# By query tiles, quads in pairs, loads by blocks and bias rows, fillers on ones, and a new order of all engines

## What was changed

Queries are made by query tile, 8 groups of 128 columns where there were 4 of 256, and the first tile's need only two tiles of x. A unit of tile 0 holds two quads (`EACH`) in the same four banks: its maxima, scores, exponentials, masks and sums take 4 steps instead of 8. One transpose serves the maxima of two quads in both tiles, and q is changed by `less`, a column of -1 and 0. Wq and Wk are loaded as four blocks of 256 KB each and Wv as two halves, each contiguous per partition, ordered with x; the biases bv and bo come as 128 equal rows laid out by the host. The fillers multiply a tile of ones, which DVE sets, and are 12 and 1 instead of 13, 3 and 3. Tile 1 has four buffers of probabilities instead of three. The orders of the four engines and all PSUM banks are new.

```diff
-SEGS = (((0, 0, 0, P), (1, P, DIAG, P - DIAG)),
+SEGS = (((0, DIAG, 0, P), (1, 0, DIAG, P - DIAG)),
         ((0, 0, 0, P), (1, P, 0, P), (2, 2 * P, 0, P), (3, 3 * P, DIAG, P - DIAG)))
 SCOLS = (P + DIAG, 3 * P + DIAG)
-HOME = (2 * P, 3 * P + DIAG)
+EACH = (2, 1)
+STEPS = tuple(QUADS // n for n in EACH)
...
-PROBS = (2, 3)
-XT_BANK = 4
-FIRST_FILL = (13, 3, 3)
-FILL_BANK = 3
+PROBS = (2, 4)
+FIRST_FILL = (12, 1)
+FILL_BANK = 7
...
+    'XXXXqkqkkkqqvkmvkqvqqkXkqqXvvqvQQrvKQsqKQKKvKMkKkkkMuKqKkVVwVqmqQkqkVQQkQqmKQKVVvQwVVMKvrKRvvQQMVVVS'
+    'VvvsvRvMSVVVrVmSSursKQQsQQuMUuUoKwRoKoSoKUSMUxMUgORUSgSdgUUddOdOOggdxdgdggggeedfdeeggeffeddfeeeeffff'
+    'efff')
...
-            sp.dma_start(wk0_sb[:], wk0).then_inc(wk0_loaded, 16)
-            sp.dma_start(wq0_sb[:], wq0).then_inc(wq0_loaded, 16)
+            def load_qk(dst, src, loaded, n):
+                sp.dma_start(dst[:, n, :], src[n]).then_inc(loaded[n], 16)
+
+            def load_v(half):
+                sp.dma_start(wv_sb[:, half, :, :], wv[half]).then_inc(wv_loaded[half], 16)
+
+            load_x(0)
+            load_x(1)
             sp.dma_start(columns[:], cols).then_inc(cols_loaded, 16)
-            sp.dma_start(wv_sb[:], wv).then_inc(wv_loaded, 16)
-            sp.dma_start(bv_sb[:], bv.partition_broadcast(P)).then_inc(bv_loaded, 16)
-            for dst, src in ((wk_sb, wk), (wq_sb, wq)):
-                sp.dma_start(dst[:], src).then_inc(wqk_loaded, 16)
+            load_qk(wk_sb, wk, wk_loaded, 0)
+            load_qk(wq_sb, wq, wq_loaded, 0)
+            load_v(0)
+            sp.dma_start(bv_sb[:], bv).then_inc(bv_loaded, 16)
+            load_qk(wk_sb, wk, wk_loaded, 1)
+            load_qk(wq_sb, wq, wq_loaded, 1)
+            load_x(2)
+            load_x(3)
+            load_v(1)
+            for n in range(2, BLOCKS):
+                load_qk(wk_sb, wk, wk_loaded, n)
+                load_qk(wq_sb, wq, wq_loaded, n)
...
-            sp.dma_start(bo_sb[:], bo.partition_broadcast(P)).then_inc(bo_loaded, 16)
+            sp.dma_start(bo_sb[:], bo).then_inc(bo_loaded, 16)
...
+            def queries(qt, blk):
+                if qt == blk == 0:
+                    v.wait_ge(cols_loaded, 16)
+                v.wait_ge(q_ps[qt], blk + 1)
                 for e, rows in enumerate(("even", "odd")):
-                    dve.tensor_scalar(q_sb[:, 2 * blk + e, :], unit_bank(("q", blk))[:, 0:LQ], col(rows), col(f"q{e}{blk}"),
-                                      ALU.mult, ALU.add).then_inc(q_ready, 1)
+                    dve.tensor_scalar(q_sb[:, 2 * blk + e, queries_of(qt)], place(("q", qt, blk), 0, P), col(rows),
+                                      col(f"q{e}{blk}"), ALU.mult, ALU.add).then_inc(q_ready[qt], 1)
 
             def maxima(qt, t):
-                if t == 0:
+                if qt == t == 0:
                     v.wait_ge(mask_ready, 2)
                     v.wait_ge(mx_ready, 2)
-                blk, e = divmod(t, 2)
-                wait(v, row_ps[qt], t - 1)
+                wait(v, row_ps[qt], (t if qt == 0 else t // 2) - 1)
                 v.wait_ge(max_ps[qt], t + 1)
                 lo = (LQ, 0)[qt]
                 for g in range(QH):
-                    part = ps[:, BANKS[("max", qt, t)][g], 0:L - lo]
-                    at = 32 * g + HD * (1 - e)
-                    dve.tensor_tensor_reduce(out=part, in0=part, in1=future[:, lo:L], scale=1.0, scalar=NEG,
-                                             op0=ALU.add, op1=ALU.max,
-                                             accum_out=mx[e][:, qt, at:at + 1]).then_inc(max_ready[qt], 1)
+                    for i in range(EACH[qt]):
+                        part = place(("max", qt, t), g, EACH[qt] * (L - lo))[:, (L - lo) * i:(L - lo) * (i + 1)]
+                        blk, e = divmod(EACH[qt] * t + i, 2)
+                        at = 32 * g + HD * (1 - e)
+                        dve.tensor_tensor_reduce(out=part, in0=part, in1=future[:, lo:L], scale=1.0, scalar=NEG,
+                                                 op0=ALU.add, op1=ALU.max,
+                                                 accum_out=mx[blk % 2][:, qt, at:at + 1]).then_inc(max_ready[qt], 1)
 
             def less_max(qt, t):
-                v.wait_ge(row_ps[qt], t + 1)
-                v.wait_ge(q_ready, t + 1)
-                part = q_sb[:, t, queries_of(qt)]
-                dve.tensor_tensor(part, part, unit_bank(("row", qt, t))[:, 0:P], ALU.subtract).then_inc(row_ready[qt], 1)
+
+                for i in range(EACH[qt]):
+                    blk, e = divmod(EACH[qt] * t + i, 2)
+                    v.wait_ge(row_ps[qt], blk + 1)
+                    part = q_sb[:, 2 * blk + e, queries_of(qt)]
+                    dve.scalar_tensor_tensor(out=part, in0=place(("row", qt, blk), 0, P), scalar=col(f"less{e}"), in1=part,
+                                             op0=ALU.mult, op1=ALU.add).then_inc(row_ready[qt], 1)
 
...
             def keep_busy(n):
 
-                for _ in range(n):
-                    mm(ps[:, FILL_BANK, 0:P], ident[:], ident[:], start=True, stop=True)
+                for _ in range(FIRST_FILL[n]):
+                    mm(ps[:, FILL_BANK, 0:P], ones[:], ones[:], start=True, stop=True)
 
             def x_transposed(n):
+                if n == 0:
+                    pe.wait_ge(ident_ready, 2)
                 pe.wait_ge(xn_ready, n + 1)
+                open_place(("x", n))
                 for c in range(NC):
-                    i = nc.tensor.transpose(ps[:, XT_BANK + n, P * c:P * c + P], xa[:, n, P * c:P * c + P], ident[:])
+                    i = nc.tensor.transpose(place(("x", n), 0, D)[:, P * c:P * c + P], xa[:, n, P * c:P * c + P], ident[:])
                 i.then_inc(xT_ps, 1)
 
-            def qk_weight(first, rest, n, c):
-                return rest[:, c, P * (n - 1):P * n] if n else first[:, c, :]
-
-            def queries(n, c):
+            def queries(qt, n, c):
                 if c == 0:
-                    open_bank(("q", n))
-                    if n == 0:
-                        pe.wait_ge(wq0_loaded, 16)
-                        pe.wait_ge(xT_ready, NT)
-                    else:
-                        pe.wait_ge(wqk_loaded, 32)
-                i = mm(unit_bank(("q", n))[:, 0:LQ], qk_weight(wq0_sb, wq_sb, n, c), xT[:, c, SHARE - 1::SHARE],
+                    pe.wait_ge(wq_loaded[n], 16)
+                    pe.wait_ge(xT_ready, 2 * qt + 2)
+                    open_place(("q", qt, n))
+                i = mm(place(("q", qt, n), 0, P), wq_sb[:, n, P * c:P * c + P], xT[:, c, LQ * qt + SHARE - 1:LQ * (qt + 1):SHARE],
                        start=(c == 0), stop=(c == NC - 1))
                 if c == NC - 1:
-                    i.then_inc(q_ps, 1)
+                    i.then_inc(q_ps[qt], 1)
 
             def keys(half, n, c):
                 if c == 0:
-                    open_bank(("kK"[half], n))
-                    if n:
-                        pe.wait_ge(wqk_loaded, 32)
-                    else:
-                        pe.wait_ge(wk0_loaded, 16)
+                    pe.wait_ge(wk_loaded[n], 16)
                     pe.wait_ge(xT_ready, 2 * half + 2)
-                i = mm(unit_bank(("kK"[half], n))[:, 0:LQ], qk_weight(wk0_sb, wk_sb, n, c), xT[:, c, LQ * half:LQ * half + LQ],
+                    open_place(("k", half, n))
...
+            def max_rows(qt, blk):
+                open_place(("row", qt, blk))
+                pe.wait_ge(max_ready[qt], 2 * QH * (blk + 1))
+                nc.tensor.transpose(place(("row", qt, blk), 0, P), mx[blk % 2][:, qt, :], ident[:]).then_inc(row_ps[qt], 1)
+
+            def score(qt, t):
+                open_place(("score", qt, t))
+                pe.wait_ge(row_ready[qt], EACH[qt] * (t + 1))
+                for i in range(EACH[qt]):
+                    quad = EACH[qt] * t + i
+                    for kb, at, lo, cols in SEGS[qt]:
+                        at += SCOLS[qt] * i
+                        for g in range(QH):
+                            rows = slice(32 * g, 32 * g + 32)
+                            mul = mm(place(("score", qt, t), g, at + cols)[:, at:], k_sb[rows, quad, P * kb:P * kb + P],
+                                     q_sb[rows, quad, P * qt + lo:P * qt + P], start=True, stop=True, tile_position=(32 * g, 0))
+                mul.then_inc(scores_ready[qt], 1)
...
-            pe.wait_ge(ident_ready, 2)
-            for n in range(NT - 1):
-                keep_busy(FIRST_FILL[n])
-                x_transposed(n)
-            for c in range(NC // 2):
-                keys(0, 0, c)
-            x_transposed(NT - 1)
-            for c in range(NC // 2, NC):
-                keys(0, 0, c)
-            for c in range(NC):
-                queries(0, c)
+            work = {"fill": keep_busy, "x": x_transposed, "k": keys, "q": queries, "v": value, "max": max_unit,
+                    "row": max_rows, "score": score, "sums": weighted_sums, "wsum": weight_sums,
```

(166 more changed lines are left out.)

305 lines of the change are left out of this document (116 added, 189 removed), and 7 rows, old and new, of the table PE_BANKS.

## The computation

```python
x = x + _L0_attn_ref(_layernorm(x), Wq, bq, Wk, bk, Wv, bv, Wo, bo)
#   q, k, v = xn @ W.T + b, split in 32 heads of 16
#   scores = q k^T / 4, causal; att = softmax(scores); out = (att v) @ Wo.T + bo
x = x + _L0_ffn_ref(_layernorm(x), w_gate, w_up, w_down)
#   _bitlinear(x, w): s = mean(|w|); x @ (round(clip(w / (s + 1e-5), -1, 1)) * s).T
#   out = _bitlinear(_bitlinear(x, w_gate) * _bitlinear(x, w_up), w_down)
```

## The kernel as it stood

| | before |
|---|---|
| median of 3 runs | 136.23 us (135.82 to 154.92) |
| the profiled execution | 135.83 us |
| its span, slowest core (cores 133.0 to 133.9 us) | 133.9 us |
| TensorE busy | 126.1 us (94%), 1574 matmuls |
| TensorE weight loads | 94.9 us (71%) |
| DVE busy | 79.1 us (59%) |
| ScalarE busy | 79.0 us (59%) |
| GpSimd busy | 57.1 us (43%) |
| chain of waits | PE 88%; DMA 4%; DVE 3%; issue 1%; ACT 1%; SPq 1% |
| DMA | 15.54 MB, granted clock of TensorE 1.0 (core 5) |

### Its profile

How to read it: one execution, slowest core, us unless ns; L and a number is a source line. 1 busy time by engine, 2 the same in 40 slices (tenths; PEclk the granted TensorE clock), 3 DMA queues, 4 the chain that set the end, 5 groups by cost and what they waited for, 6 DMA issues and landing times.

```text
span 133.9 us, 4024 instructions; the slowest of 8 cores (133.0 to 133.9 us)
## 1 busy us (share of the span) xinstructions
PE 126.1 (94%) x1574; PEld 94.9 (71%) x1574; DVE 79.1 (59%) x257; ACT 79.0 (59%) x138; POOL 57.1 (43%) x115
## 2 busy tenths in 40 slices
PE   5959999999999999999999998999999999999991
PEld 5957856778777777857555384696999665899970
DVE  0772266890864488568889786986556645222222
ACT  4024334469679959993974965975888206245510
POOL 7522000000778093892755419613298127341510
PEclk9999999999999999999999999999999999999999
DMA  4899999999988995000000000000000000000004
GB/s 135 177 317 279 317 339 334 317 264 283 347 230 234 352 291 191 23 0 5 0 2 5 0 5 0 5 0 5 0 5 5 0 5 0 0 5 0 2 5 157
DMA packets 5602, 15.54 MB, mean 116 GB/s; under 512 B 624, under 2 KB 880, under 8 KB 5456
## 3 DMA queue, kind: packets, MB, share of 16 engines
q1 hardware_dynamic: 5584, 15.28, 37.1%
HBM read 14.76 MB, written 0.52 MB: 114 GB/s over the span
## 4 chain that ended last, share of the span: by engine, by line
PE 88%; DMA 4%; DVE 3%; issue 1%; ACT 1%; SPq 1%
PE ps L856 15%; PE ps L777 12%; PE ps L766 11%; PE ps L790 11%; PE ps L805 10%; PE ps L818 7%; PE ps L869 7%; PE ps L753 6%; PE ps L835 5%; DMA xa<-in_xk 4%; PE ps L797 2%; DVE stats L658 1%; PE ps L843 1%; PE ps L739 1%; ACT probs L461 1%
## 5 line engine op out<-in xcount | busy, mean ns | idle before, releaser
L560 DVE CUSTOM_DVE_ANT_0 ps<-ps,future 128x256 f32<-128x256 f32 (+1 forms) x64 | 33.8, 591 | 9.1 <-PE ps L790 9.1
L461 ACT ACTIVATE probs<-ps 128x384 f32<-128x384 f32 (+1 forms) x32 | 21.0, 701 | 11.3 <-PE ps L805 11.1
L394 POOL TENSOR_SCALAR_AFFINE_SELECT probs<-probs 128x128 f32<-128x128 f32 (+1 forms) x48 | 15.2, 339 | 19.1 <-ACT probs L461 19.0
L777 PE MATMUL ps<-wv_sb,xT 128*128 128x256 f32 x64 | 18.4, 395 | 0.0
L766 PE MATMUL ps<-xT,wk_sb 128*128 128x256 f32 x64 | 17.9, 389 | 0.0
L409 POOL TENSOR_SCALAR wg_sb<-wg_sb,winv 128x688 f32<-128x688 f32 x8 | 6.7, 839 | 23.3 <-DVE winv L616 23.3
L805 PEld LDWEIGHTS ps<-q_sb,k_sb 32*128 32x128 f32 x384 | 12.2, 185 | 5.6 <-issue 4.2
L790 PE MATMUL ps<-k_sb,q_sb 32*128 32x256 f32 (+1 forms) x128 | 14.8, 531 | 0.9 <-issue 0.7
L805 PE MATMUL ps<-q_sb,k_sb 32*128 32x128 f32 (+1 forms) x384 | 14.3, 278 | 0.9 <-DVE q_sb L568 0.5
L777 PEld LDWEIGHTS ps<-wv_sb,xT 128*128 128x128 f32 x64 | 11.3, 189 | 3.8 <-issue 1.8
L766 PEld LDWEIGHTS ps<-xT,wk_sb 128*128 128x128 f32 x64 | 11.0, 191 | 3.2 <-issue 1.4
(11 more groups left out here) (82 smaller groups left out, 245.3 us busy)
## 6 DMA issues: line engine op xcount, KB each, us to landing
wg_sb<-in_wg SPq DMA_DIRECT2D x4, 688.0 KB, 18.3
wu_sb<-in_wu SPq DMA_DIRECT2D x4, 688.0 KB, 25.7
wd_sb<-in_wd SPq DMA_DIRECT2D x5, 512.0 KB, 15.7
xa<-in_xk SPq DMA_DIRECT2D x4, 256.0 KB, 4.4
wv_sb<-in_wv SPq DMA_DIRECT2D x1, 1024.0 KB, 9.6
wo_sb<-in_wo SPq DMA_DIRECT2D x1, 1024.0 KB, 27.6
wk_sb<-in_wk SPq DMA_DIRECT2D x1, 768.0 KB, 12.2
wq_sb<-in_wq SPq DMA_DIRECT2D x1, 768.0 KB, 13.9
```

What stands on the lines that cost most here:

```text
L394: pool.affine_select(out=part, in_=part, compare_op=ALU.is_ge, fill=0.0, base=SHARE - 1, pattern=[[0, part.shape[1]], [SHARE, DIAG]], chan ...
L461: act.activation(probs[qt][t % PROBS[qt]][:, 2 * n:2 * n + 2, 0:SCOLS[qt]], ps[:, bank:bank + 2, 0:SCOLS[qt]], ACT.Exp, scale=HD ** -0.5). ...
L560: dve.tensor_tensor_reduce(out=part, in0=part, in1=future[:, lo:L], scale=1.0, scalar=NEG, op0=ALU.add, op1=ALU.max, accum_out=mx[e][:, qt ...
L777: i = mm(unit_bank(("vV"[late], n))[:, 0:HF], xT[:, c, at:at + P], wv_sb[:, c, HF * half:HF * (half + 1)], start=(c == 0), stop=(c == NC - 1))
```

## On the chip

Faster: a run takes 3.8% less time than it did.

The changed kernel takes 130.83 us (median of 4 runs) against 136.02 us before (4 runs): ratio 0.962, 95% interval 0.959 to 0.965. Faster, by 5.2 us.

The account below looks back on a forecast made before the run. The prediction took TensorE to bound the kernel and summed opening -1.4, row maxima -1.1, queries +2.5 and pairs with small stalls -0.8 to -0.8 us, from 136.2 to 135.4 us, with 132.6 to 137.6 us in 8 of 10.

Parts of the forecast that it names:

- the first product earlier: Opening: with only tiles 0 and 1 and two weight blocks needed first, projections begin some 2.0 us earlier.
- transposes of tile 2 now in the dense part: Opening: tile 2's transposes, 0.66 us, move inside the dense part, leaving a net gain of about 1.4 us.
- 8 row transposes fewer: Row maxima: two quads share one transpose, 8 instead of 16; half of their 2.3 us in the chain, -1.1 us.
- queries in halves: Query projections: 16 products of 256 columns become 32 of 128, at a price of +2.5 us.
- quads in pairs, and small waits: Paired quads save ScalarE and GpSimd fixed costs and some TensorE waits; with the small stalls, -0.8 us.
- the opening: Start of the kernel: second weight block lands near 8.9 us, projections begin 2.0 us earlier, net about -1.4 us.
- That TensorE bounds the kernel: Whole kernel: TensorE runs nearly without a gap from 10.91 to 131.2 us, 120 us of its own work.
- The price of the queries: Query projections: 353 ns per 128-column pair in the fillers, 11.3 us for 32 against 8.0 us, taken as +2.5 us.
- The strongest way to the other side: Late loads stall TensorE by 2 us early and queries cost the full 3.3 us, giving 138.2 us.

## Afterwards

### Why the prediction was wrong

The forecast was 135.4 us within 132.6 to 137.6, a gain of 0.8 us. The gain was 5.2 us. The main cause is that TensorE changes less often between whole-array, row-tiled and column-tiled matmuls, since the first query tile's maxima, scores and sums run in pairs of quads: 32 stretches of one kind where there were 44, an estimated 3.9 of the 5.1 us in the spans. With one whole-array product moved in between the two quads of 10 of the 12 pairs, and no other difference, the cores at full clock took 133.2 us against 128.45, which is what the kernel took before (133.5).

The start times give nearly the same size without that run. From the first product on, the tiled matmuls take 38.5 us before and 36.9 us after from start to start, 1.06 us of the latter in one wait; the whole-array matmuls next to them lose 4.7 us over their usual pace before and 3.6 us after. Together that is 3.7 us.

| term | predicted | measured | from |
|---|---|---|---|
| the first product earlier | -2.0 | -1.4 | mean of 8 cores, 10.28 to 8.88 us |
| transposes of tile 2 now in the dense part | +0.66 | +0.4 | 4 more at 109 ns |
| 8 row transposes fewer | -1.1 | -0.5 | changed kernel with each row transpose issued twice, +0.55 |
| queries in halves | +2.5 | 0.0 | kernel before with its queries in halves, ratio 1.0007 |
| quads in pairs, and small waits | -0.8 | -3.9 | estimate: 12 stretches fewer at 0.32 us, the price of a split without its longer waits |
| the rest, waits above all | none | +0.3 | difference; gaps over 125 ns are about 2.8 us before and 3.5 us after in the slowest cores |
| sum, in the spans | -0.8 | -5.1 | 133.6 to 128.5 us |

Between forecast and measurement lie 4.3 us. The pairs were put 3.1 us too low and the queries 2.5 us too dear; the opening, the row transposes and the rest take 1.3 us of that back. The new orders of the engines and the fourth buffer of probabilities were not taken out by themselves: of them the table shows only the +0.3 us that is left.

- **That TensorE bounds the kernel** and the rest counts only where it delays a matmul was right. But I took its time from the first key on as work of its own. A part of it was neither work nor idle: going over to tiled matmuls and back. The page can't show it as waiting, since matmul ends are modelled and TensorE's busy share stays as high in such a stretch as elsewhere; it shows where the same two whole-array matmuls take 0.43 us in one place and 0.63 in another, and where two quads' maxima take 0.65 us each alone and 1.07 us together. The Trainium skill has a rule in "TensorEngine Tiling (Array Packing)", section Key Properties: changing the tiling mode, as against the tile, drains the engine. The times just given agree with it. The gain from pairs was put at 0.8 us, as fixed costs of ScalarE and GpSimd and waits of TensorE; this was the mis-sized term that mattered most, and it had the wrong mechanism, as the waits did not shrink.
- **The price of the queries** (+2.5 us) is the step that failed outright. I took 353 ns for two 128-column matmuls with their weight loads from the first row of fillers, 26 instructions in 4.59 us, and held that the load, 170 ns, sets the pace. That row spans two paces. Between 2 and 4 us 11 matmuls run, between 4 and 6 us 17; start to start they are 213 ns apart until 4.6 us and 112 ns from there on. The clock column says 1.00 for both, but the first record of the clock on that core is at 4.64 us; on core 0 it is at 7.25 us, and all 26 first fillers are 213 ns apart. So the early ones ran at the lower level of the clock, as half the pace says. In the stretches, lines of the fillers alone before the change:

```profile
2.00:4.00 2.00, 2.00 (x11) 2.00 (x11) 1.00 0.94 290
4.00:6.00 2.00, 2.00 (x17) 2.00 (x16) 1.00 0.89 140
```

  At the upper level a 128-column instruction goes out every 112 to 115 ns, half of a 256-column one, so 32 products of 128 columns cost what 16 of 256 do. The load does not set the pace: the loads of the changed kernel's query matmuls last 189 ns in the mean. The Trainium skill says in "TensorE: Matmul & The Clock Gate", Part 1, that the throttled state is the default and activity releases it; by that rule the first fillers are no measure of later matmuls, and the 213 and 112 ns here agree.
- **The opening** was right in its outcome and wrong in what bound it. Forecast was a start with the landing of the second weight block near 8.9 us, read from tile 3 of x at 8.93 us; that was when DVE turned to the tile, which had landed at 8.4 us. The block landed at 8.6 us in the slowest core and at 7.0 to 8.6 us on all eight, and the first product came 0.5 to 1.8 us later, 0.10 us behind ScalarE's copy of tile 1 on every core. I also set the start against the core that starts last (11.02 us); the mean core gained 1.4 us. With tiles 2 and 3 of x loaded ahead of the weights, and fillers to hold the clock, the first product is 2.25 us later and the kernel takes 133.5 us, so the early start goes through to the end undiminished.
- **The row transposes** were worth less than half of their share in the chain: one more costs 104 ns of issue, and half of that shows in the time.
- **The small waits** did not shrink: about 2.8 us before and 3.5 us after, by the gaps over 125 ns beyond what the same neighbours take elsewhere. The largest is new, a score that waits 1.06 us for an exponential of 0.91 us, the first of two in a row, to leave its banks:

```profile
PE ps L836 <- ACT probs L515: 1.1, 1, 1.1
```

The strongest way to the other side, a stall for late loads, appeared small: 0.3 us for the second key block.

### What to carry to other kernels

Count how often TensorE changes its tiling, and put tiled units of one kind side by side, with banks enough for it; here each stretch saved was worth about 0.3 us that no wait shows. Take the price of a matmul from a stretch where the clock is up and its neighbours are of its kind, by instructions per time, not from warm-up fillers or a line's mean duration. When a start is moved, ask what TensorE does in the gap: with tiles 2 and 3 of x loaded first, the first product came 2.0 us later in the mean and the kernel took 4.7 us more; with fillers in the gap, it came 2.25 us later and the kernel took 2.7 us more.

### What the runs showed of the hardware that was not expected

- With tiles 2 and 3 of x loaded ahead of the weights, TensorE issued no matmul for 2.4 to 4.1 us after some 6.5 us of fillers and transposes. Six of eight cores had their granted clock fall to 0.5 at 9.7 to 12.5 us, and it stayed there for 3.4 to 6.8 us, also through 3.0 to 5.7 us of dense work. The length of the gap alone doesn't tell which: a core with 3.3 us kept 1.0, one with 2.8 us lost it. 12 fillers in the gap kept all 8 at 1.0.
- With the row transposes doubled and the loads as in the changed kernel, one core fell to 0.5 from 9.6 to 13.0 us although no gap in its matmuls was longer than 1.03 us, and its span was 131.1 us against 128.6 us of the least delayed core; another with a gap of 2.0 us kept 1.0. So the short opening too can lose the clock.
- A float32 matmul of 128 columns with its own weight load was issued in half the time of one of 256: 16 in 2.05 us against 8 in 2.05 us.
- Whole-array matmuls pay on both sides of a tiled stretch, about 0.1 us each: four take 1.06 us between two stretches and 0.86 us elsewhere.
